# Output projection and residual addition of chunks 0 to 2 moved into the scan of the next chunk

**Trace summary.** One profiled execution on the slowest core, in us unless ns is written; L12 is line 12 of the kernel. 1 busy time (PEld: TensorE's weight loads), 2 busy tenths in 40 slices (PEclk: granted clock), 3 DMA queues, 4 the chain that ended last, 5 costly groups with the idle time before them and its releaser, 6 DMA issues.

```text
span 2873.9 us, 42845 instructions
## 1 busy us (share of the span) xinstructions
PE 2469.2 (86%) x11706; PEld 1072.1 (37%) x11706; DVE 2247.9 (78%) x2618; ACT 2046.1 (71%) x3303; POOL 1527.1 (53%) x841
## 2 busy tenths in 40 slices
PE   5888988889898888888888888885599989999998
PEld 2244432444433444444444444433232222222233
DVE  3689967799855899999999999956278878888421
ACT  1799955899726999999999999912326556566720
POOL 2289951599802899999999999930400000000000
PEclk9799998899998999999999999985769999999999
DMA  3212100322102111211211111120230010000000
GB/s 54 57 51 69 44 19 0 95 59 58 28 0 62 44 37 37 56 36 37 59 37 37 37 33 37 37 45 0 87 111 6 12 28 6 12 7 0 1 0 22
DMA packets 64881, 104.53 MB, mean 36 GB/s; under 512 B 15852, under 2 KB 23023, under 8 KB 64688
## 3 DMA queue, kind: packets, MB, share of 16 engines
q1 hardware_dynamic: 62320, 95.47, 12.6%
q0 software_dynamic: 2464, 7.87, 1.4%
HBM read 77.20 MB, written 16.52 MB: 33 GB/s over the span
## 4 chain that ended last, share of the span: by engine, by line
PE 48%; ACT 22%; DVE 13%; issue 11%; DMA 2%; SPq 1%; ACTq 1%; DVEq 1%; POOL 0%; POOLq 0%
ACT region L641 11%; PE bank L1198 8%; ACT weights L665 7%; DVE region L892 7%; PE bank L1311 6%; PE bank L1182 6%; PE bank L1340 5%; PE bank L1324 5%; PE bank L1215 2%; PE bank L1094 2%; PE bank L1430 2%; PE bank L1381 1%; PE bank L1127 1%; DVE region L817 1%; DMA spare<-c_row 1%
## 5 line engine op out<-in xcount | busy, mean ns | idle before, releaser
L495 POOL TENSOR_TENSOR region<-region,c_row 128x1024 f32<-128x1024 f32 x576 | 1250.5, 2212 | 52.4 <-DVE region L892 51.2
L892 DVE TENSOR_TENSOR_SCAN region<-weights,state,bank 128x512 f32<-128x512 f32 x864 | 1028.6, 1259 | 23.8 <-PE bank L1198 21.5
L641 ACT ACTIVATE region<-scratch,spare 128x384 f32<-128x384 f32 x1344 | 793.8, 606 | 11.4 <-PE bank L1198 10.9
L1198 PE MATMUL bank<-ident,region 128*128 128x128 f32 x4608 | 641.5, 283 | 156.8 <-ACT region L641 142.2
L1198 PEld LDWEIGHTS bank<-ident,region 128*128 128x128 f32 x4608 | 501.9, 143 | 641.9 <-DVE region L892 469.6
L1182 PE MATMUL bank<-region,fold 128*64 128x512 f32 x2304 | 633.6, 630 | 29.3 <-DVE region L858 26.5
L973 DVE TENSOR_REDUCE max_part<-bank 128x1 f32<-128x512 f32 x768 | 478.2, 683 | 128.8 <-PE bank L1311 128.6
L725 ACT ACTIVATE scratch<-bank 128x1024 f32<-128x1024 f32 x384 | 373.1, 1021 | 229.6 <-PE bank L1340 229.4
L665 ACT ACTIVATE weights<-scratch,a 128x512 f32<-128x512 f32 x576 | 412.5, 716 | 11.6 <-DVE region L892 11.4
L665 ACT ACTIVATE weights<-spare,a 128x512 f32<-128x512 f32 x576 | 409.6, 711 | 3.4 <-DVE region L892 3.3
L892 DVE TENSOR_TENSOR_SCAN region<-weights,bank 128x512 f32<-128x512 f32 x288 | 328.1, 1202 | 29.1 <-PE bank L1198 22.1
(11 more groups left out here) (198 smaller groups left out, 1818.3 us busy)
## 6 DMA issues: line engine op xcount, KB each, us to landing
c_row<-c_rows SPq DMA_DIRECT2D x384, 128.0 KB, 2.9
spare<-region SPq DMA_DIRECT2D x12, 384.0 KB, 6.3
scratch<-region SPq DMA_DIRECT2D x12, 384.0 KB, 6.8
delta_rows<-region SPq DMA_DIRECT2D x6, 768.0 KB, 4.1
spare<-delta_rows SPq DMA_DIRECT2D x6, 768.0 KB, 8.7
scratch<-delta_rows SPq DMA_DIRECT2D x6, 768.0 KB, 8.5
qk_parts<-scratch SPq DMA_DIRECT2D x12, 384.0 KB
qk_parts<-region SPq DMA_DIRECT2D x12, 384.0 KB
```

The lines of the kernel that those rows point to most:

```text
L495: pool.tensor_tensor(group[:, :, 0:CK], group[:, :, 1:CK + 1], c_row[:, i, :].unsqueeze(1).broadcast_to([P, 2, CK]), ALU.mult).then_inc(s_ ...
L641: act.activation(bu_t[:, i, b, :, m, :], dtu_t[:, 4 * c + b], ACT.Copy, scale=b_t[:, bass.ds(s * 2 + ((4 * c + b) * n + 2 * i + m), 1)]).t ...
L892: dve.tensor_tensor_scan(h_slot[:, NJ * i + j, half, 1:CK + 1], a_slot[:, (UNITS * i + u_) % A_SLOTS, :], bn(BU_BANK + (UNITS * i + u_) % ...
L1198: ins = pe.transpose(bank[:, BU_BANK + (UNITS * i + u_) % BU_BANKS, b * P:(b + 1) * P], bu_t[:, i, b, u_].rearrange("p n d -> p (n d)"), i ...
```

**Timings so far.**

| what | value |
|---|---|
| median of 3 runs | 2874.75 us (2872.55 to 2877.49) |
| profiled execution: time, span | 2875.9 us, 2873.9 us |
| busy over the span: TensorE, VectorE, ScalarE, GpSimd | 86%, 78%, 71%, 53% |
| busy in 1190 to 1419 us (229.0 us, most of chunk 1 of block 2): TensorE, VectorE, ScalarE, GpSimd | 198.9, 226.0, 226.9, 226.7 us |
| one scan of a unit (line 892, VectorE, six in a step), mean | 1259 ns |
| one product with C (line 495, GpSimd, three in a step), mean | 2212 ns |
| one part of the input products (line 475, GpSimd, one in a step), mean | 854 ns |

**Reference program.**

```python
# one block; h is the state, 384 channels x n states
deltaA = exp(delta[..., None] * A)
dBu = delta[..., None] * Bm[:, :, None, :] * u[..., None]
h[t] = deltaA[t] * h[t - 1] + dBu[t]
y = einsum('bldn,bln->bld', h, Cm) + u * D
x = x + (y * silu(res)) @ out_proj_w        # output projection and residual addition
```

**Change tried.** The projection of chunk c is done in the scan of chunk c + 1, one matmul beside each unit group: the first half of the channels in the first pair of steps, the second half in the last pair. Both go through PSUM bank 7, and VectorE adds each half to `resid` between two scans. Only chunk 3 is still projected after the scan, in banks 3 and 4. Since bank 7 is taken, the zeros that `carry` adds now lie in SBUF, in `max_part`, which is set to zero once. The waits on `resid` now count by halves.

```diff
-OUT_BANKS = ((3, 4), (5, 6), (0, 1), (2, 7))
+OUT_BANK, LAST_BANKS = 7, (3, 4)
...
+        zeros = max_part[:].rearrange("p a b -> p (a b)")[:, 0:UNITS]
...
+            link(dve.memset(max_part[:], 0.0))
             for k in range(NB):
...
-                dve.wait_ge(s_bt, k + 1)
-                link(dve.memset(bank[:, 7, 0:UNITS], 0.0))
+                def add_out(c, half, b):
+
+                    dve.wait_ge(s_outproj, 2 * (NC * k + c) + half + 1)
+                    dve.tensor_tensor(resid[:, half, ck(c)], resid[:, half, ck(c)], bn(b, CH), ALU.add).then_inc(s_resid_half[half], 1)
 
                 def carry(s, i, done):
 
                     dve.wait_ge(s_scan, s * UNITS + done)
                     dve.tensor_tensor(state[:, bass.ds(s, 1), :].rearrange("p a (g h) -> p (a g) h", h=2),
-                                      h_slot[:, NJ * i:NJ * i + NJ, :, CK], bank[:, 7, 0:UNITS].rearrange("p (g h) -> p g h", h=2),
+                                      h_slot[:, NJ * i:NJ * i + NJ, :, CK], zeros.rearrange("p (g h) -> p g h", h=2),
                                       ALU.add).then_inc(s_carry, 1)
...
                                 if c and end == "first" and i == 0 and u_ == UNITS - 1:
                                     take_y(c - 1)
+                                if c and i == 1 and (end, u_) in (("first", UNITS - 1), ("last", 1)):
+                                    add_out(c - 1, int(end == "last"), OUT_BANK)
                     pair_steps(dve, pairs, scan_dve)
                 take_y(NC - 1)
-                for c in range(NC):
-                    dve.wait_ge(s_outproj, NC * k + c + 1)
-                    first, second = OUT_BANKS[c]
-                    dve.tensor_tensor(resid[:, :, ck(c)], resid[:, :, ck(c)], bank[0:CH, first:second + 1:second - first, :],
-                                      ALU.add).then_inc(s_resid, 1)
+                for half in range(2):
+                    add_out(NC - 1, half, LAST_BANKS[half])
...
+                def project_out(c, half, j, b):
+
+                    if b == OUT_BANK and half and j == 0:
+                        pe.wait_ge(s_resid_half[0], NC * k + c + 1)
+                    elif b == OUT_BANK and c and j == 0:
+                        pe.wait_ge(s_resid_half[1], NC * k + c)
+                    ins = pe.matmul(bn(b, CH), w_out_sb[:, k, j, half * CH:(half + 1) * CH], gate[:, j, ck(c)],
+                                    start=j == 0, stop=j == NJ - 1)
+                    if j == NJ - 1:
+                        ins.then_inc(s_outproj, 1)
+
...
+                                if c and (end == "first" and i == 1 or end == "last" and i == 0):
+
+                                    project_out(c - 1, int(end == "last"), j, OUT_BANK)
                     pair_steps(pe, pairs, scan_pe)
-
-                def project_out(c):
-
-                    for i in range(2):
-                        for j in range(NJ):
-                            ins = pe.matmul(bank[0:CH, OUT_BANKS[c][i], :], w_out_sb[:, k, j, i * CH:(i + 1) * CH], gate[:, j, ck(c)],
-                                            start=j == 0, stop=j == NJ - 1)
-                    ins.then_inc(s_outproj, 1)
-
 
                 done = PAIR0[k] + NC * pairs
                 pe.wait_ge(s_scan, UNITS * done)
-                project_out(0)
-                project_out(1)
                 for j in range(NJ):
                     add_up(0, 1, j, NJ * (done - 1) + j + 1, last=True)
                 pe.wait_ge(s_y, NC * (k + 1))
-                project_out(2)
-                project_out(3)
+                for half in range(2):
+                    for j in range(NJ):
+                        project_out(NC - 1, half, j, LAST_BANKS[half])
```

More of the change, by code:

```diff
@@ L207, in build @@
         s_resid = sem("s_resid")
+        s_resid_half = [sem(f"s_resid_half{i}") for i in range(2)]
         s_sum = sem("s_sum")
@@ L412, in _ @@
                     pair_steps(sp, pairs, load_c)
-            sp.wait_ge(s_resid, NC * (NB + 1))
+            sp.wait_ge(s_resid_half[1], NC * NB)
             for t, name in ((width_mask, "width_mask"), (group_ones, "group_ones"), (sum_pick, "sum_pick"), (sum_spread, "sum_spread"),
@@ L504, in _ @@
                         scan_pool(s, "first" if s == 0 else "last" if s == pairs - 2 else "")
-            pool.wait_ge(s_resid, NC * (NB + 1))
+            pool.wait_ge(s_resid_half[1], NC * NB)
             pool.wait_ge(f_w_raw, 32)
@@ L553, in norm_act @@
                     if r < 2:
-                        act.wait_ge(s_resid, NC * r + (c + 1 if r else NC))
+                        act.wait_ge(s_resid, NC)
+                        if r:
+                            for half in range(2):
+                                act.wait_ge(s_resid_half[half], NC * (r - 1) + c + 1)
                         src = resid
@@ L1055, in norm_pe @@
                     if r < 4:
-                        pe.wait_ge(s_resid, NC * (r + 1))
+                        pe.wait_ge(s_resid_half[1], NC * r)
                     else:
@@ L1063, in norm_pe @@
                 else:
-                    pe.wait_ge(s_resid, NC * (r + 1))
+                    pe.wait_ge(s_resid, NC)
+                    pe.wait_ge(s_resid_half[1], NC * r)
                 if between:
```

**Predicted.** VectorE, ScalarE and GpSimd were taken as nearly full in the scan, TensorE's projections as the chain at block ends. 2875 - 52 (block ends) + 12 (additions) + 200 (carry waits) = 3035 us, range 2865 to 3075.

**After the run.** New time over old: 1.0573, so slower.

| | before | after |
|---|---|---|
| median | 2875.97 us (4 runs) | 3039.76 us (3037.02 to 3045.35, 4 runs) |
| ratio, 95% interval | | 1.0573 (1.0557 to 1.0590) |
| span of the profiled execution | 2873.9 us | 3039.9 us |
| block ends, last scan to last addition to `resid`, blocks 0, 1, 2 | 28.7, 28.7, 28.7 us | 11.4, 12.4, 12.5 us |
| scan of the three blocks, first to last scan instruction, sum | 1417.0 us | 1638.2 us |

The change made the kernel 5.7% slower. The block ends give 50 us, and the scan takes 221 us more, nearly all of it in chunks 0 to 2. The gating is VectorE's multiplication of a chunk's sum, `take_y`; it runs after the first step of the next chunk, so each chunk here is cut one step late.

The account below looks back on a forecast made before the run.

Parts of the forecast that it names:

- The wait: In the scan, a carry with both operands in SBUF waits until GpSimd's current instruction ends, losing about 1.5 us.
- Its repetition: In the scan, each of 144 carries meets GpSimd's third product again; 1.4 us each, about 200 us in all.
- Its condition: At the carry in the scan, the wait comes from both operands of VectorE's addition being in SBUF; no separate size.
- The block ends: After each block's last scan, 28.7 us falls to some 11, saving about 17 us in three blocks, 52 in all.
- The moved work: In the scan, VectorE's additions cost nine chunks 1.2 to 1.4 us each, 12 us; TensorE has room for the projections.

**Why the prediction was right on the time, and where its terms were wrong.**

The main cause of the slowdown is the operand of the carry, VectorE's copy of a step's last column into `state`, made as an addition with zeros. The change needs PSUM bank 7 for the projections, so the zeros moved to SBUF, and a carry that took 137 ns in the mean takes 1640 ns, 144 times. Moving the zeros alone, with nothing else changed, made the kernel 181 us slower (2877.6 to 3058.9 us). Taking the zeros' place with a PSUM operand, with all the rest of the change kept, took 172 us off it (3039.8 to 2867.3 us). TensorE's granted clock is not what slowed the scan: in block 2's scan its mean fell from 0.99 of full speed to 0.93 (mostly the upper level, 2.4 GHz, in both), with TensorE busy 84% of the time instead of 86%, but over the three scans VectorE stood idle no longer than before (43.8 against 46.5 us).

- **The wait.** The prediction read, from an addition of two SBUF operands that took 1.76 us alone and 4.86 us beside a GpSimd product, that such a carry would wait for GpSimd. It does: every carry that takes more than 0.2 us ends 0.02 to 0.03 us after a GpSimd instruction does. With GpSimd's products cut in two the mean fell to 1002 ns, and 113 of the 127 carries over 0.2 us ended with the GpSimd instruction under way. The Trainium skill, SBUF — State Buffer, section "SBUF: two separate sides", describes a port pair that VectorE and GpSimd share and that one instruction holds whole while the other is blocked; the trace agrees with it in the changed kernel, where carries of six columns took up to 1978 ns beside products of 2189 ns.

- **Its repetition.** That each carry would again meet the third product of GpSimd was right. The step takes 8.59 us (carries at 1008.72 and 1017.31 us), where the prediction had about 8.7, and 7.20 us in the same place of the kernel before. The predicted loss of 200 us was somewhat too large: the kernel loses 172 us between the PSUM operand and the zeros in SBUF with the rest of the change in place, and 181 us when the zeros alone are moved; the scan grows by 179 and 191 us. With the zeros alone moved the carries themselves are 227 us longer (19.7 to 246.6 us), and most of the difference is other waits that they hide: VectorE's idle time in the scans fell from 46.5 to 18.2 us.

- **Its condition.** The prediction put the wait down to both operands being in SBUF. That is too narrow. With a carry of a single SBUF operand and a constant the kernel took 3038.2 us and the carry 1655 ns. The scans themselves (864 of them 1256 ns in the mean, 1259 before) and the additions to `resid` (652 to 684 ns), which have an operand in PSUM, do not wait. The Trainium skill, Advanced Engine Details and Errata, section "VectorE Performance Modes", says that a tensor-scalar instruction from SBUF to SBUF can use both read ports, of which the second is GpSimd's too; the one-operand addition of 1536 columns in 0.95 us, against 1.76 us with two operands, agrees with it. Whether the carry of six columns works that way no run shows.

- **The block ends.** The prediction expected 17 us less at each of three; they are 17.2, 16.2 and 16.2 us shorter (28.7 us to 11.4, 12.4 and 12.5).

- **The moved work: the step that failed.** The prediction charged the scan with 12 us of additions and put the projections there at nothing, because TensorE had room. With the carry's operand back in PSUM the scan still grows by 42 us: 13.6 us of VectorE's busy time, mostly the 18 additions of 0.68 us, and 28.4 us of idle time, most of it waiting for TensorE. In TensorE's stream the projection stands ahead of the transposes that the next scan needs, just behind the wait for the gating (VectorE's multiplication that closes a chunk): at the start of chunk 2 of block 2 VectorE waits 2.44 us instead of 0.69. So the move is worth 10 us (2877.6 to 2867.3, ratio 0.9961, 0.9945 to 0.9977) and not the 40 us that the prediction's sum gave it; with the zeros in SBUF in both kernels it is worth 19 us (3058.9 to 3039.8).

The main cause was foreseen, but that the forecast of 3035 us comes so near to the 3039.8 measured is luck, as two errors cancel: 30 us too much for the moved work's worth (40 against 10), and 28 us too much for the carry's wait (200 against 172).

**What to carry to other kernels.**

Before a buffer is moved from PSUM to SBUF, look at what reads it on VectorE while GpSimd is busy: a tiny instruction that works from SBUF alone took up to 1978 ns here beside GpSimd products of 2189 ns, while one with an operand in PSUM took 138 ns. Such a wait is drawn as busy time of the small instruction, so a mean of 1640 ns for six columns is the sign to look for, and the ends of the other engine's instructions tell what it waited for. TensorE was busy 86% of the time and still had no room at a place where its next instructions were already awaited. Work put in such a stream may do better behind those; that was not tried here.

**What was not expected of the hardware.**

A VectorE instruction with a single SBUF operand waited for GpSimd like one with two (1655 and 1640 ns). And waiting VectorE does not always get its turn when one GpSimd instruction ends: with the products halved to about 1.2 us, twelve of the 144 carries took 3.24 to 4.11 us and ended only as GpSimd ran out of ready work.
